# First feed-forward of a fused network: first layer and convolution as one layer with three tapped weight matrices

## What was changed

The three taps are multiplied into the ternary first-layer weights once (`wtap`, three float32 matrices of 128 x 512), from a matmul with a matrix of ones that spreads the taps over the partitions. The input is dequantised token by token on VectorE, in four instructions for each chunk (`dequantized`), transposed in float32, and copied by ScalarE into a zero-padded buffer `xpad`; the convolution's three matmuls for each k read that. The first layer's own matmuls, the spread of the input's steps, its copy, ScalarE's `quantized` and VectorE's `hidden` are gone. On TensorE `first_input(c + 1)` now stands ahead of `convolved(c, 3)`, and on VectorE `dequantized(c + 2)` stands between `hidden_quantized(c)` and `highest(c + 1, 0)`.

```diff
-        wq1, wq2 = s.sb("wq1", [P, F], BF16), s.sb("wq2", [P, K, D], BF16)
+        wq1, wq2 = s.sb("wq1", [P, F]), s.sb("wq2", [P, K, D], BF16)
+        wtap = s.sb("wtap", [P, 3, F])
...
-        xq = s.sb("xq", [P, TC, D], BF16)
-        xqT = s.sb("xqT", [P, CH], BF16)
-        spread1 = s.sb("spread1", [P, CH])
-        hpad = s.sb("hpad", [P, K, BC, S + 2])
-        taps = s.sb("taps", [P, K * 3, P])
+        xq = s.sb("xq", [P, TC, D])
+        xpad = [s.sb(f"xpad{u}", [P, BC, S + 2]) for u in range(2)]
+        taps = s.sb("taps", [P, 3, K, P])
...
                 def first_input(c):
                     pe.wait_ge(xq_ready, c + 1)
+                    if c:
+                        pe.wait_ge(xpad_ready, c)
                     for i in range(TC):
-                        last = pe.transpose(p_x[:, i, :], xq[:, i, :], core.ident_bf[:])
+                        last = pe.transpose(p_x[:, i, :], xq[:, i, :], core.ident[:])
                     last.then_inc(x_turned, 1)
-                    pe.wait_ge(deq1_ready, c + 1)
-                    spread(p_spread, deq1, spread1_done)
-
-                def first(c):
-                    pe.wait_ge(xqT_ready, c + 1)
...
-                        pe.matmul(p_h[:, k, :], wq1[:, k * P:(k + 1) * P], xqT[:], start=True, stop=True).then_inc(h_done, 1)
...
                 def convolved(c, k):
-                    pe.wait_ge(hpad_ready, c * K + k + 1)
+                    pe.wait_ge(xpad_ready, c + 1)
+                    if c:
+                        pe.wait_ge(g_ready, c * K - K + k + 1)
                     for side in range(3):
-                        last = pe.matmul(p_h[:, k, :].rearrange("p (b n) -> p b n", n=S), taps[:, 3 * k + side, :],
-                                         hpad[:, k, :, side:side + S], start=(side == 0), stop=(side == 2))
+                        last = pe.matmul(p_h[:, k, :].rearrange("p (b n) -> p b n", n=S), wtap[:, side, k * P:(k + 1) * P],
+                                         xpad[c % 2][:, :, side:side + S], start=(side == 0), stop=(side == 2))
                     last.then_inc(conv_done, 1)
 
+                pe.wait_ge(taps_ready, 1)
+                for side in range(3):
+                    last = pe.matmul(p_h[:, side, :], core.ones[:], taps[:, side, :, :].rearrange("p k n -> p (k n)"), start=True, stop=True)
+                last.then_inc(taps_spread, 1)
                 first_input(0)
-                first(0)
-                pe.wait_ge(taps_ready, 1)
+                pe.wait_ge(wtap_ready, 3)
                 for c in range(NC):
                     convolved(c, 0)
                     convolved(c, 1)
...
                     convolved(c, 2)
                     if c:
                         spread_up(c - 1)
-                    convolved(c, 3)
                     if c + 1 < NC:
                         first_input(c + 1)
+                    convolved(c, 3)
                     if c:
                         second(c - 1)
-                    if c + 1 < NC:
-                        first(c + 1)
...
+                def tapped_weights():
+                    dve.wait_ge(taps_spread, 1)
+                    for side in range(3):
+                        dve.tensor_tensor(wtap[:, side, :], wq1[:], p_h[:, side, :], ALU.mult).then_inc(wtap_ready, 1)
...
+                def dequantized(c):
+                    dve.wait_ge(raised_ready, c + 1)
+                    dve.wait_ge(deq1_ready, c + 1)
                     if c:
-                        dve.wait_ge(spread1_done, c)
-                    dve.tensor_scalar(deq1[:], peak[:], 1e-5, wstep[:, 0:1], ALU.max, ALU.mult).then_inc(deq1_ready, 1)
-
-                def hidden(c):
-                    dve.wait_ge(spread1_ready, c + 1)
-                    for k in range(K):
-                        dve.wait_ge(h_done, c * K + k + 1)
-                        if c:
-                            dve.wait_ge(conv_done, c * K - K + k + 1)
-                        dve.tensor_tensor(hpad[:, k, :, 1:S + 1], p_h[:, k, :].rearrange("p (b n) -> p b n", n=S),
-                                          spread1[:].rearrange("p (b n) -> p b n", n=S), ALU.mult).then_inc(hpad_ready, 1)
+                        dve.wait_ge(x_turned, c)
+                    for i in range(TC):
+                        last = dve.tensor_scalar(xq[:, i, :], raised[:, i, :], ROUND, deq1[:, i:i + 1], ALU.subtract, ALU.mult)
+                    last.then_inc(xq_ready, 1)
...
                 quantized_weights(0, "w1T", wq1[:])
                 quantized(0)
+                tapped_weights()
+                dequantized(0)
                 quantized_weights(1, "w2T", wq2[:].rearrange("p k n -> p (k n)"))
-                dve.wait_ge(pads_ready, 1)
-                hidden(0)
                 quantized(1)
+                dequantized(1)
                 highest(0, 0)
-                hidden(1)
                 highest(0, 1)
                 for c in range(NC):
                     hidden_peak(c)
                     if c + 2 < NC:
                         quantized(c + 2)
                     hidden_quantized(c)
+                    if c + 2 < NC:
+                        dequantized(c + 2)
                     if c + 1 < NC:
                         highest(c + 1, 0)
-                    if c + 2 < NC:
-                        hidden(c + 2)
-                    if c + 1 < NC:
                         highest(c + 1, 1)
                     output(c)
...
-                def quantized(c):
-                    act.wait_ge(raised_ready, c + 1)
-                    if c:
-                        act.wait_ge(x_turned, c)
-                    act.activation(xq[:], raised[:], ACT.Identity, bias=from_int[:, 0:1]).then_inc(xq_ready, 1)
-
-                def first(c):
+                def padded(c):
                     act.wait_ge(x_turned, c + 1)
-                    act.copy(xqT[:], p_x[:].rearrange("p i n -> p (i n)")).then_inc(xqT_ready, 1)
-                    act.wait_ge(spread1_done, c + 1)
-                    act.copy(spread1[:], p_spread[:].rearrange("p i n -> p (i n)")).then_inc(spread1_ready, 1)
+                    if c >= 2:
+                        act.wait_ge(conv_done, (c - 1) * K)
+                    act.copy(xpad[c % 2][:, :, 1:S + 1], p_x[:].rearrange("p i n -> p (i n)").rearrange("p (b n) -> p b n", n=S))\
+                        .then_inc(xpad_ready, 1)
...
                     if c + 2 < NC:
                         norm.on_scalar(act, c + 2)
+                    if c + 1 < NC:
+                        padded(c + 1)
                     gated(c, 3)
-                    if c + 1 < NC:
-                        first(c + 1)
...
-                pool.memset(hpad[:], 0.0).then_inc(pads_ready, 1)
+                for u in range(2):
+                    pool.memset(xpad[u][:], 0.0).then_inc(pads_ready, 1)
```

More of the change, by code:

```diff
@@ L875, in stage_l0_ffn @@
         wmean, winv = s.sb("wmean", [P, 2]), s.sb("winv", [P, 2])
-        wq1, wq2 = s.sb("wq1", [P, F], BF16), s.sb("wq2", [P, K, D], BF16)
+        wq1, wq2 = s.sb("wq1", [P, F]), s.sb("wq2", [P, K, D], BF16)
+        wtap = s.sb("wtap", [P, 3, F])
         wstep = s.sb("wstep", [P, 2])
-        to_int, from_int = s.sb("to_int", [P, 1]), s.sb("from_int", [P, 1])
+        to_int = s.sb("to_int", [P, 1])
         peak, inv, up, deq1 = (s.sb(n, [P, TC]) for n in ("peak", "inv", "up", "deq1"))
@@ L891, in stage_l0_ffn @@
         hq = s.sb("hq", [P, K, CH], BF16)
-        p_x = s.ps("p_x", [P, TC, P], BF16)
-        p_spread = s.ps("p_spread", [P, TC, P])
+        p_x = s.ps("p_x", [P, TC, P])
         p_h = s.ps("p_h", [P, K, CH])
@@ L896, in stage_l0_ffn @@
         p_y = s.ps("p_y", [P, TC, P])
[L897 to L904, removed]
+        (wabs_ready, wsum_done, wq_ready, taps_ready, taps_spread, wtap_ready, pads_ready, xq_ready, x_turned, xpad_ready, deq1_ready,
+         conv_done, g_ready, top_ready, top_turned, up2_ready, spread2_done, hq_ready, y_done, up_ready, raised_ready, peak2_ready,
+         scaled, x_done, stats_ready, ints_ready, steps_sem) = s.sems_of(
+            "wabs_ready wsum_done wq_ready taps_ready taps_spread wtap_ready pads_ready xq_ready x_turned xpad_ready deq1_ready "
+            "conv_done g_ready top_ready top_turned up2_ready spread2_done hq_ready y_done up_ready raised_ready peak2_ready "
+            "scaled x_done stats_ready ints_ready steps")
         norm = NormedOnScalar(core, s, raised_ready)
@@ L921, in first_input @@
                     pe.wait_ge(xq_ready, c + 1)
+                    if c:
+                        pe.wait_ge(xpad_ready, c)
                     for i in range(TC):
-                        last = pe.transpose(p_x[:, i, :], xq[:, i, :], core.ident_bf[:])
+                        last = pe.transpose(p_x[:, i, :], xq[:, i, :], core.ident[:])
                     last.then_inc(x_turned, 1)
-                    pe.wait_ge(deq1_ready, c + 1)
-                    spread(p_spread, deq1, spread1_done)
-                def first(c):
```

(47 more changed lines are left out.)

## The computation

```python
def act_quant(x):
    scale = 127.0 / jnp.clip(jnp.max(jnp.abs(x), axis=-1, keepdims=True), 1e-05)
    return jnp.clip(jnp.round(x * scale), -128, 127) / scale
def weight_quant(w):
    scale = 1.0 / jnp.clip(jnp.mean(jnp.abs(w)), 1e-05)
    return jnp.clip(jnp.round(w * scale), -1, 1) / scale
def bit_linear(x, w):                       # value of the forward pass
    return jnp.einsum('bsd,hd->bsh', act_quant(x), weight_quant(w))

h = bit_linear(x, w1)                       # 128 -> 512
h = depthwise_conv1d(h.transpose(0, 2, 1), conv_w, conv_b)   # 3 taps along the sequence, zero padding of 1
h = jax.nn.silu(h.transpose(0, 2, 1))
return bit_linear(h, w2)                    # 512 -> 128
# the caller: x = x + _L0_ffn_ref(_layernorm(x), w1, conv_w, conv_b, w2)
```

## Where the time went without the edit

| what | value |
|---|---|
| time, median of three executions | 1116.97 us (1116.35 to 1122.05) |
| span of the profiled execution | 1116.9 us |
| TensorE matmul / VectorE / ScalarE / GpSimd busy in the span | 752.8 / 760.6 / 404.8 / 380.6 us |
| first instruction of this stage, last of it on VectorE | 119.27 us, 211.27 us |
| last instruction of this stage on GpSimd | ends at 204.41 us |
| first instruction of the next stage | 212.15 us |
| first tap matmul | starts at 133.64 us |
| the four transposes of `turn_top` | start at 152.77, 170.03, 186.63 and 198.36 us; 0.60 us for each of the first three, 1.12 us for the last |

### Its profile

The page is one execution under the profiler, slowest core; times in us unless marked ns, Lnnn a source line. Parts: engine busy times, 40 slices in busy tenths (PEclk is TensorE's granted clock), DMA queues, the critical chain, the costliest instruction groups (busy, mean ns, idle before and its releaser), DMA issues. The chain is left out here.

```text
span 1116.9 us, 21671 instructions
## 1 busy us (share of the span) xinstructions
PE 752.8 (67%) x7873; PEld 553.6 (50%) x7883; DVE 760.6 (68%) x2393; ACT 404.8 (36%) x775; POOL 380.6 (34%) x478
## 2 busy tenths in 40 slices
PE   4787488466666958353799655439799999951232
PEld 2565244245454936331798434225678787730111
DVE  4789568699994247555588357674356787859985
ACT  3688543243333044231223242415254444420121
POOL 3554699333334041057244100010022222214454
PEclk9899699555555669555899959759799999975555
DMA  8500000011100050011644200000000000000000
GB/s 306 186 2 2 1 1 1 5 56 54 42 1 1 2 88 6 1 57 48 196 162 155 90 1 1 1 0 1 1 2 3 3 2 3 2 1 1 9 10 19
DMA packets 23419, 42.56 MB, mean 38 GB/s; under 512 B 2658, under 2 KB 13507, under 8 KB 22580
## 3 DMA queue, kind: packets, MB, share of 16 engines
q1 hardware_dynamic: 21044, 36.50, 9.9%
q0 software_dynamic: 2272, 4.69, 1.3%
HBM read 22.56 MB, written 8.40 MB: 28 GB/s over the span
## 5 line engine op out<-in xcount | busy, mean ns | idle before, releaser
L3061 POOL TENSOR_TENSOR l3x_probs<-l3x_E,l3x_inv 128x1024 f32<-128x1024 f32 x16 | 30.9, 1933 | 98.9 <-DVE l3x_inv L3103 98.9
L2054 POOL DMA_INDIRECT moe_replies<-l1gb_inbox x39 | 37.7, 967 | 56.8 <-DVE l1gb_inbox L2203 52.2
L362 ACT ACT_TABLE_LOAD x8 | 10.3, 1283 | 114.8 <-PEq L151 114.8
L2154 ACT ACTIVATE l1gb_hidden<-l1gb_hidden 128x512 f32<-128x512 f32 x39 | 24.6, 630 | 74.9 <-DVE l1gb_hidden L2189 70.6
L2100 PE MATMUL l1gb_p_h<-l1gb_xT,l1gb_w_now 128*128 128x128 f32 x312 | 44.6, 288 | 6.1 <-issue 5.0
L680 POOL TENSOR_TENSOR l0x_kspread<-l0x_kT,l0x_groupmask 128x512 f32<-128x512 f32 x32 | 32.7, 1042 | 44.7 <-ACT l0x_kT L604 44.6
L963 PE MATMUL l0f_p_h<-l0f_hpad,l0f_taps 128*128 128x512 f32 x96 | 43.2, 596 | 3.3 <-DVE l0f_hpad L1025 3.2
L3089 DVE TENSOR_REDUCE l3x_top<-l3x_p_s 128x8 f32<-128x512 f32 x32 | 20.6, 686 | 35.9 <-PE l3x_p_s L2932 35.9
L2100 PEld LDWEIGHTS l1gb_p_h<-l1gb_xT,l1gb_w_now 128*128 128x128 f32 x312 | 39.5, 198 | 10.2 <-issue 9.3
L3522 PE MATMUL l3fb_p_h<-identity_bf,l3fb_hq 128*128 128x128 bf16 x64 | 8.3, 310 | 52.7 <-DVE l3fb_hq L3401 49.6
L3387 POOL TENSOR_TENSOR l3fb_h_a<-l3fb_h_a,l3fb_h_big 128x512 f32<-128x512 f32 x16 | 22.6, 1434 | 58.3 <-DVE l3fb_h_big L3381 58.3
(11 more groups left out here) (696 smaller groups left out, 2439.5 us busy)
## 6 DMA issues: line engine op xcount, KB each, us to landing
l1gb_w_now<-params_l1w SPq DMA_DIRECT2D x39, 256.0 KB, 2.6
params_l1w<-in_l1w SPq DMA_DIRECT2D x2, 2048.0 KB, 11.9
l_toeplitz<-s4d_lags SPq DMA_DIRECT2D x64, 64.0 KB
moe_slots<-l1f_blank SPq DMA_DIRECT2D x1, 2535.0 KB, 15.8
l1gb_inbox<-moe_slots SPq DMA_DIRECT2D x9, 260.0 KB, 4.7
params_l3x<-in_l3x SPq DMA_DIRECT2D x1, 2048.0 KB, 22.2
l1g_rows<-moe_replies SPq DMA_DIRECT2D x8, 256.0 KB, 5.6
params_l2x<-in_l2x SPq DMA_DIRECT2D x1, 1028.5 KB, 15.9
```

Of the source, the lines that this page charges most:

```text
L2054: pool.indirect_dma_start(moe.replies[:, :], bass.IndirectOffsetOnAxis(inbox[:, j, D:D + 1].bitcast(I32), 0), outbox[:, j, :], None).then_ ...
L3061: pool.tensor_tensor(Pn[:], E[:], wide(inv[:].rearrange("p a j -> p j a").unsqueeze(3), [P, J, 2, S]), ALU.mult)\
```

## Forecast, written ahead of the run

TensorE and VectorE were taken as both nearly full in this stage, with a new chain between them setting the cycles. The sum was 1117.0 - 2 + 3.7 + 4 = about 1122.5 us, range 1115 to 1127.

## Timing with the edit

New time over old: 1.0097, so slower.

The changed kernel took 1130.57 us (1128.15 to 1132.08 in six executions); the kernel before took 1121.1 us on the same chips (1116.35 to 1123.48, six executions). The medians differ by 9.5 us. The ratio that the measurement gives is 1.0097, with a 95% interval of 1.007 to 1.0123: slower by about 10.9 us (7.8 to 13.8), where 5.5 had been forecast, and outside the range that was given.

The account below looks back on a forecast made before the run.

Parts of the forecast that it names:

- Less work on TensorE ahead of the first turn: From stage start to first turn: removing the first layer, one spread and the scaling shortens TensorE's work by about 2 us.
- A chain of rounding, dequantising, transposes and the last quarter: Between TensorE and VectorE: two cycles take 18.8 us where they took 17.3 and 16.6, so 3.7 us are lost.
- About 0.8 us of dequantising for each chunk: On VectorE, after the rounding: dequantising adds about 0.8 us per chunk, so transposes can start 8.9 us after the turn.
- The fallen clock: TensorE's clock falls after idleness in two cycles and before the first input: about 2 us each, 4 to 5 in all.
- A gain bounded by GpSimd: GpSimd ends its stage work at 204.4 us, 7 ahead of the stage's end, so a gain couldn't pass 8 us.
- full clock with VectorE as the strongest way to a faster kernel: In the stage: clock stays full and VectorE, relieved of 1.7 us a chunk, replaces the chain as pace-setter; 1113 us.

## Afterwards

### Why the prediction was wrong in size

The change put VectorE's dequantising of the next input behind the rounding of the chunk before, and TensorE's transposes of that input ahead of the last quarter of the convolution. The stage is counted here from its first instruction to VectorE's last, and a cycle from one transpose of the highest hidden values (`turn_top`, a turn) to the next. The main cause of the measured 10.9 us is the wait that this makes on TensorE, 7.2 and 8.5 us in two of four chunks, in which a queue worked in order could not start work that was ready. Two things made it expensive, and without them the changed order lengthened the stage by only 0.3 us: five of the eight dequantising instructions in those chunks were held by a GpSimd instruction, and with the idle time TensorE's clock fell to 1.2 GHz.

- **Less work on TensorE ahead of the first turn, 2 us gained.** Right in its number, and partly by luck: the way from the stage's start to that turn fell from 33.5 to 31.3 us although the clock had fallen there too, which made the first three quarters of the convolution 2.2 us longer (10.09 us against 7.93 in the next chunk). The prediction had put that fall under the clock.
- **A chain of rounding, dequantising, transposes and the last quarter, cycles of 18.8 us.** Right as a mechanism and, once its two extra costs were taken away, in size: with the raised input in PSUM and TensorE's idle time filled with matmuls, the cycles were 18.7 and 18.2 us, and the stage 92.3 us against 92.0 before and 102.8 changed. The forecast loss of 3.7 us in the cycles was 3.1 there. Two misses offset each other in it: the sum set 9.9 us of TensorE work end to end behind the dequantising, where overlapping instructions took 9.2, and the transposes started 9.6 and 9.1 us after the turn, where 8.9 was forecast.
- **About 0.8 us of dequantising for each chunk.** This is the term that failed. It took 2.88 and 3.90 us in the two chunks where it is on the path, 5.2 us more than forecast, nearly all of the 6.0 us by which TensorE's idle time was longer: 7.2 and 8.5 us where 4.8 was expected. The size was right for VectorE by itself; that GpSimd, busy for 8.2 of 8.5 us there, could hold the instruction was not counted. With GpSimd's table left out of the stage the same four instructions took 0.87 us and the stage 96.3 us in place of 102.8; with their input in PSUM they took 1.11 us and the stage 97.7 us.
- **The fallen clock, 4 to 5 us in all.** The right mechanism, mis-sized. The prediction named three falls, two in the cycles and one at the start, took about 4 us of slow work and 2 us of loss for each, which would be 6, and put 4 us into its sum. In the two cycles alone 5.9 us of work behind each idle stretch ran almost wholly at 1.2 GHz, and the loss was 5.3 us; the fall at the start cost the 2.2 us named above. Filling the idle time of the cycles with 6.2 us of useless matmuls each kept the clock at 2.4 GHz and made the stage 6.1 us shorter (102.8 to 96.7 us), of which about 1 us was not clock but a scaling factor that GpSimd did not hold in that run. The longer idle time does not explain the size: with GpSimd's table left out it was 4.4 us, and the last quarter of the convolution still took 4.86 and 5.00 us, against 5.10 and 4.81 in the changed kernel and 2.74 at full clock.
- **The two costs against each other.** Counted from the kernel with its input in PSUM and its idle time filled, which has neither, the hold of the dequantising adds 4.1 us to the two cycles (18.7 and 18.2 to 20.4 and 20.7) and the fallen clock 4.2 (to 20.5 and 20.6). Both together add 10.4 (to 23.2 and 24.2), so 2.1 us come only when they meet. About 1 us of these is again the held scaling factor of the second cycle.
- **A gain bounded by GpSimd, and full clock with VectorE as the strongest way to a faster kernel.** Neither came into play. GpSimd's last instruction of the stage ended 1.8 us earlier than before, and the stage 10.7 us later. VectorE, relieved of the scaling, was idle while TensorE caught up: 0.00 us busy from 161.6 to 167.5 us.

The Trainium skill, on its page "SBUF — State Buffer", section "Who interferes with whom", states that a VectorE instruction in a mode with two ports and a GpSimd instruction contend for one shared pair of ports, and that the one which issues second fully blocks. The trace agrees: 0.28 us with GpSimd idle against 1.28 to 1.30 for the five that were held, beside GpSimd instructions of mostly 1.26 to 1.33 us. The same section of the Trainium skill also says that a VectorE instruction with at most one SBUF input outside those modes does not contend, and the run with the input in PSUM agrees, with 0.335 to 0.352 us for all sixteen.

Putting the last quarter of the convolution back ahead of the transposes on TensorE, and its Silu ahead of the copy on ScalarE, with nothing else, shortened the stage by 6.0 us to 96.9. It did not bring the old time back, since the transposes of the input still waited 4.0 and 4.9 us, now ahead of the second layer. With the input in PSUM as well the stage took 93.8 us and the kernel 1.0015 times that before (0.9992 to 1.0037), which is no measurable difference.

What stays open: the ratios of five of the six experiments lie 0.2 to 0.4% above what their stages' lengths give (with the input in PSUM, 1.0092 measured against 1.0051 from the stage). The shares of the hold, the clock and the order therefore rest on the stage's length, in one profiled execution of each kernel. The part of the kernel outside this stage varied from execution to execution, and what moves it was not looked into; the two fastest of the ten executions with PSUM and filled idle time, 1111.58 and 1114.11 us, had a mean granted clock of 0.769 and 0.767, the others, 1119.55 to 1123.65 us, one of 0.755 to 0.758. In the changed kernel itself the stage's 10.8 us and the ratio's 10.9 agree, within an interval of 7.8 to 13.8.

### What to carry to other kernels

When an instruction is moved ahead of ready work in a queue that is worked in order, price the whole way to what it waits for, through the other engines, and put behind it only what truly needs it. A small VectorE instruction on SBUF of the kind held here, beside a busy GpSimd, should be priced at up to one GpSimd instruction, not by its own size; splitting a job into four such instructions gives it four chances to be held, of which two and three came true here. And where TensorE will stand idle for several us, look in the rows for what its clock did after idle stretches of that length, and charge the work behind it at the lower level.

### What the runs showed of the hardware

A VectorE `TENSOR_SCALAR` of 128 x 128 float32 from SBUF took 0.28 us alone, 0.34 us from PSUM, and up to 1.30 us beside GpSimd, where five of the eight in the two late chunks were held. Even the scaling factors of the hidden values, 128 x 4 elements, were held: their median was 1.302 us in the changed kernel and 0.224 with GpSimd idle. The first row is from the changed kernel, the second from the one with GpSimd idle.

```profile
L1042 DVE TENSOR_SCALAR l0f_deq<-l0f_peak,l0f_wstep x4: 222/1302/1307, 152.2 to 212.0; 128x4 f32<-128x4 f32 x4
```

```profile
L1042 DVE TENSOR_SCALAR l0f_deq<-l0f_peak,l0f_wstep x4: 222/224/224, 150.3 to 203.5; 128x4 f32<-128x4 f32 x4
```

Which instruction is held changes from run to run: with the order on TensorE put back and GpSimd as busy, all four of these took 0.22 us, and the instruction ahead of them, of the same size, 0.83 to 1.15 in three of the four.

GpSimd pays too, in both cycles: those of its instructions that began while VectorE's rounding of 128 x 2048 elements was under way took 2.24 and 2.13 us in place of 1.27. This is the first.

```profile
157.64 2.24 POOL L806 TENSOR_TENSOR l0f_s4d_pb<-l0f_s4d_qim,s4d_mim 128x512 f32<-128x512 f32 x1
```

The other surprise is that useless matmuls in an idle stretch shortened a stage by 6%, from 102.8 to 96.7 us.
